# Rearrangements in a perceiver block: b2 on VectorE, biased exponentials, a token sum in halves, transpositions between expert products, and the transposed context from ScalarE's queue

**Profiler page.** One profiled execution on the slowest core, in us unless ns is written; L12 is line 12 of the kernel. 1 busy time (PEld: TensorE's weight loads), 2 busy tenths in 40 slices (PEclk: granted clock), 3 DMA queues, 4 the chain that ended last, 5 costly groups with the idle time before them and its releaser, 6 DMA issues.

```text
span 122.1 us, 2320 instructions; the slowest of 8 cores (118.8 to 122.1 us)
## 1 busy us (share of the span) xinstructions
PE 114.1 (93%) x970; PEld 78.9 (65%) x970; DVE 48.0 (39%) x111; ACT 34.5 (28%) x75; POOL 27.2 (22%) x49
## 2 busy tenths in 40 slices
PE   5989998999999999999999998899999899999950
PEld 2358977889688888888789984557454233455610
DVE  0305445275958762124010004277536584120033
ACT  4007132467477652523002110140014000305000
POOL 6300001909699318000000001201300410000001
PEclk9999999999999999999999999999999999888885
DMA  0799999999810008998799985999989999300000
GB/s 21 110 308 292 315 293 230 169 356 419 332 65 0 0 3 311 309 284 306 231 338 359 268 343 172 284 338 284 284 213 259 386 386 365 145 0 0 5 0 11
DMA packets 4730, 26.86 MB, mean 220 GB/s; under 512 B 712, under 2 KB 1968, under 8 KB 3312
## 3 DMA queue, kind: packets, MB, share of 16 engines
q1 hardware_dynamic: 4720, 26.72, 70.3%
HBM read 26.68 MB, written 0.03 MB: 219 GB/s over the span
## 4 chain that ended last, share of the span: by engine, by line
PE 56%; issue 24%; DVE 7%; DMA 5%; POOL 5%; ACT 1%; POOLq 0%; SPq 0%; DVEq 0%
PE B L440 5%; PE A L412 5%; DMA Wq<-in_Wq 5%; PE A L413 5%; PE A L414 5%; PE C L362 4%; PE C L363 4%; PE C L364 4%; PE B L357 3%; PE C L399 3%; PE A L362 3%; PE A L363 2%; PE A L364 2%; PE C L487 2%; POOL rstd L1050 2%
## 5 line engine op out<-in xcount | busy, mean ns | idle before, releaser
L357 PE MATMUL B<-warm 128*128 128x512 bf16 x55 | 16.7, 440 | 1.3 <-POOL warm L1061 1.3
L1050 POOL TENSOR_TENSOR rstd<-mv,pw 64x1 f32<-64x1 f32 (+1 forms) x6 | 3.3, 544 | 64.4 <-DVE mv L840 37.5
L1079 POOL TENSOR_SCALAR X<-X,rowinv 128x1024 f32<-128x1024 f32 x8 | 9.0, 1124 | 24.6 <-DVE rowinv L899 24.6
L893 DVE TENSOR_TENSOR PT_lo<-B,PT_hi 128x512 fp32r<-128x512 f32 x16 | 10.2, 680 | 7.1 <-ACT PT_hi L712 7.1
L883 DVE TENSOR_REDUCE negmax<-A 128x1 f32<-128x1024 f32 x8 | 9.7, 1218 | 5.9 <-PE A L414 5.9
L412 PE MATMUL A<-ctxT_hi,qp_hi 128*128 128x512 f32 x28 | 11.6, 414 | 0.3 <-DVE qp_lo L875 0.3
L413 PE MATMUL A<-ctxT_lo,qp_hi 128*128 128x512 f32 x28 | 11.0, 392 | 0.0
L414 PE MATMUL A<-ctxT_hi,qp_lo 128*128 128x512 f32 x28 | 11.0, 391 | 0.0
L712 ACT ACTIVATE PT_hi<-B 128x512 fp32r<-128x512 f32 x16 | 8.7, 599 | 7.5 <-PE B L440 7.5
L357 PEld LDWEIGHTS B<-warm 128*128 128x128 bf16 x55 | 5.3, 107 | 8.2 <-issue 3.0
L741 ACT ACTIVATE X<-A,negmax 128x1024 f32<-128x1024 f32 x8 | 9.0, 1120 | 4.1 <-DVE negmax L883 4.1
(11 more groups left out here) (150 smaller groups left out, 174.5 us busy)
## 6 DMA issues: line engine op xcount, KB each, us to landing
W<-in_W SPq DMA_DIRECT2D x8, 2048.0 KB, 17.2
self_w<-in_self_w SPq DMA_DIRECT2D x1, 1536.0 KB, 24.9
ctx_raw<-in_ctx SPq DMA_DIRECT2D x2, 512.0 KB, 14.6
Wv<-in_Wv SPq DMA_DIRECT2D x1, 1024.0 KB, 19.2
Wo<-in_Wo SPq DMA_DIRECT2D x1, 1024.0 KB, 21.6
b1bc<-in_b SPq DMA_DIRECT2D x8, 128.0 KB, 16.5
Wq<-in_Wq SPq DMA_DIRECT2D x2, 256.0 KB, 6.5
WkT<-in_WkT SPq DMA_DIRECT2D x2, 256.0 KB, 6.9
```

What stands on the lines that cost most here:

```text
L357: mm(free, warm[:, 0:P], warm[:, 0:free.shape[1]], start=True, stop=True)
L893: nc.vector.tensor_tensor(PT_lo[g][:, w, r, :], B[:, b, :].rearrange("p (j n) -> p j n", n=P), f(PT_hi[g][:, w, r, :]), sub).then_inc(lo_o ...
```

**Old kernel.**

| | before |
|---|---|
| time, median of 3 | 123.47 us (122.71 to 123.78) |
| the profiled execution: its time, its span | 124.28 us, 122.1 us |
| spans of the 8 cores | 118.8 to 122.1 us |
| mean granted clock, cores 0 to 3, cores 4 to 7 | 0.986, 0.963 (medians) |
| PE, DVE, ACT, POOL busy | 114.1, 48.0, 34.5, 27.2 us |
| DMA in the slice from 3.05 to 6.1 us | 0.7 of 16 engines, 110 GB/s |
| DMA in the slice from 6.1 to 9.2 us | 0.9 of 16 engines, 308 GB/s |
| first conversion of the transposed context | from 10.28 us, ScalarE |

**Computes.**

```python
x = x + xattn(_layernorm(x), ctx)            # softmax(q k^T / 8) v, then Wo, bo
x = x + attn(_layernorm(x))                  # (softmax(q k^T / 16) + rel_bias) v, layernorm with gamma, beta
x = x + ffn(_layernorm(x))
# ffn: y = x + layernorm(causal attention of x)
logits = flat @ gate_W
topv, topi = jax.lax.top_k(logits, K)
w = jax.nn.softmax(topv, axis=-1)
combine = jnp.sum(jax.nn.one_hot(topi, E, dtype=flat.dtype) * w[..., None], axis=1)
h = jax.nn.relu(jnp.einsum('nd,edf->enf', flat, W1) + b1[:, None, :])
eo = jnp.einsum('enf,efd->end', h, W2) + b2[:, None, :]
moe = jnp.einsum('ne,end->nd', combine, eo)
out = y + layernorm(moe.reshape(b, t, d), ln2_g, ln2_b)
```

**Modification.** The transposed context is loaded by ScalarE's queue at the start. The scale of the self-attention goes into the copy of the queries; the exponentials of the first half of the heads take the negated row maximum as bias and read PSUM, in four instructions, while the second half is shifted by VectorE as before; VectorE writes both parts of Vblk. b2 is no longer a product that starts the expert sums: it is loaded broadcast to the partitions, and VectorE adds its weighted sum. The weights of the tokens (`gate_weights`) are made by four products of 128 rows, one `hidden` earlier. The transpositions of set 1 stand between the two outputs of set 0. The last weighting, the token sum and the statistics go in two halves of 128 columns. The counts of `keep_warm` change with it.

```diff
@@ loads, SyncE
-            for i in range(2):
-                w = slice(i * BANK // 2, (i + 1) * BANK // 2)
-                load(ctxT_raw[:, 0, :, w], a["ctxT"][0][:, :, w], in_ctxT[i])
-            load(ctxT_raw[:, 1, :, :], a["ctxT"][1], in_ctxT[2])
...
-            load(b2[:, :], a["b2"], in_small)
...
+            for e in range(NE):
+                load(b2bc[(e % ES) * OWN:(e % ES + 1) * OWN, e // ES, :], a["b2"][e].partition_broadcast(OWN), in_b2)
             load_set(W2, "W2", 1, in_W2)
@@ TensorE
-                keep_warm(4, B[:, 0, :])
+                keep_warm(2, B[:, 0, :])
...
-            keep_warm(4, A[:, 3, :])
+            keep_warm(11, A[:, 3, :], BANK // 2)
...
-                                  W2[s][:, h, e, i, :], start=False, stop=(ft == FT - 1), skip_group_check=True)
+                                  W2[s][:, h, e, i, :], start=(ft == 0), stop=(ft == FT - 1), skip_group_check=True)
...
-                mm(CHOSEN, const("tokenrep")[0:OWN, :], cw[:, :], start=True, stop=True).then_inc(cwx_mm, 1)
-
-            for s in reversed(range(NSET)):
-                pe.wait_ge((mv_ok, vb_v)[s], (5, 2)[s])
-                if s == 1:
-                    pe.wait_ge(vb_a, 2)
                 for e in range(ES):
-                    mm(C[e * OWN:(e + 1) * OWN, s, 0:D],
-                       ident[0:NE, s * ES + e:s * ES + e + 1].broadcast_to([NE, OWN]), b2[:, :],
-                       start=True, stop=False, skip_group_check=True)
-            keep_warm(2, A[:, 3, :])
+                    own = slice(e * OWN, (e + 1) * OWN)
+                    last = mm(CHOSEN[own, :], const("tokenrep")[:, own], cw[:, :], start=True, stop=True,
+                              skip_group_check=True)
+                last.then_inc(cwx_mm, 1)
...
             hidden(0, 1)
+            gate_weights()
             hidden(1, 0)
             hidden_T(0, 0)
-            gate_weights()
             hidden_T(0, 1)
             hidden(1, 1)
             expert_out(0, 0)
-            expert_out(0, 1)
             hidden_T(1, 0)
             hidden_T(1, 1)
+            expert_out(0, 1)
             expert_out(1, 0)
             expert_out(1, 1)
-            pe.wait_ge(eo_ok[1], 1)
-            mm(A[0:OWN, 0, 0:D], const("tokensel"), eo[:, 1, :], start=True, stop=True).then_inc(moe_mm, 1)
+            for h in range(2):
+                pe.wait_ge(eo_ok[1], h + 1)
+                mm(A[0:OWN, h, 0:P], const("tokensel"), eo[:, 1, h * P:(h + 1) * P], start=True,
+                   stop=True).then_inc(moe_mm, 1)
@@ ScalarE
+            for i in range(2):
+                w = slice(i * BANK // 2, (i + 1) * BANK // 2)
+                act.dma_start(ctxT_raw[:, 0, :, w], a["ctxT"][0][:, :, w]).then_inc(in_ctxT[i], 16)
+            act.dma_start(ctxT_raw[:, 1, :, :], a["ctxT"][1]).then_inc(in_ctxT[2], 16)
             rows_T(0, NQ)
...
-                for h in range(2):
-                    act.wait_ge(sshift_ok, 2 * s + h + 1)
-                    rows = E[0:2 * nq, 2 * h:2 * h + 2, :]
-                    nc.scalar.activation(rows, rows, ACT.Exp, scale=SSCALE).then_inc(sexp_ok, 1)
+                act.wait_ge(smax_ok, s + 1)
+                for i in range(2):
+                    for c in range(2):
+                        w = slice(c * NQ, (c + 1) * NQ)
+                        last = nc.scalar.activation(E[0:2 * nq, i, w], A[0:2 * nq, i, w], ACT.Exp,
+                                                    bias=nm[0:2 * nq, i, c:c + 1])
+                last.then_inc(sexp_ok, 1)
+                act.wait_ge(sshift_ok, s + 1)
+                nc.scalar.activation(E[0:2 * nq, 2:4, :], E[0:2 * nq, 2:4, :], ACT.Exp).then_inc(sexp_ok, 1)
...
-                    copy(eo[:, 0, :], C[:, 0, 0:D], cwcol[:, 0:1]).then_inc(eo_ok[0], 1)
@@ VectorE
+            link(nc.vector.tensor_scalar(b2sum[:, :], b2bc[:, 1, :], cwcol[:, 1:2], None, ALU.mult))
+            link(nc.vector.scalar_tensor_tensor(out=b2sum[:, :], in0=b2bc[:, 0, :], scalar=cwcol[:, 0:1],
+                                                in1=b2sum[:, :], op0=ALU.mult, op1=ALU.add))
+            dve.wait_ge(eo_mm, 1)
+            weighted(0, slice(0, D), b2sum[:, :], C[:, 0, 0:D]).then_inc(eo_ok[0], 1)
             dve.wait_ge(eo_ok[0], 1)
             dve.wait_ge(eo_mm, 2)
-            nc.vector.scalar_tensor_tensor(out=eo[:, 1, :], in0=C[:, 1, 0:D], scalar=cwcol[:, 1:2], in1=eo[:, 0, :],
-                                           op0=ALU.mult, op1=ALU.add).then_inc(eo_ok[1], 1)
-            dve.wait_ge(moe_mm, 1)
-            statistics(A[0:OWN, 0, 0:D])
+            for h in range(2):
+                w = slice(h * P, (h + 1) * P)
+                weighted(1, w, eo[:, 0, w], C[:, 1, w]).then_inc(eo_ok[1], 1)
+            half_statistics((A[0:OWN, 0, 0:P], A[0:OWN, 1, 0:P]), ((moe_mm, 1), (moe_mm, 2)))
```

More of the change, by code:

```diff
@@ L94, in perceiver_block @@
         gate = sb(ctx, "gate", [P, KD, NE])
-        b2 = sb(ctx, "b2", [NE, D])
         biasT = sb(ctx, "biasT", [P, NPAIR, NQ])
@@ L107, in perceiver_block @@
         topf = sb(ctx, "topf", [OWN, 8])
-        cw = sb(ctx, "cw", [OWN, NE])
+        cw = sb(ctx, "cw", [P, NE])
         cwm = sb(ctx, "cwm", [P, NSET, ES])
@@ L148, in perceiver_block @@
         b1bc = sb(rb, "b1bc", [P, NSET, FF])
+        b2bc = sb(rb, "b2bc", [P, NSET, D])
+        b2sum = sb(rb, "b2sum", [P, D])
         hid = sb(rb, "hid", [P, NSET, FF])
@@ L175, in perceiver_block @@
         in_b1 = sem("in_b1")
+        in_b2 = sem("in_b2")
         in_W1 = [[sem(f"in_W1_{s}_{h}") for h in range(2)] for s in range(NSET)]
@@ L225, in perceiver_block @@
         kblk_ok = sem("kblk_ok")
-        vb_a = sem("vb_a")
-        vb_v = sem("vb_v")
+        vb_ok = sem("vb_ok")
+        smax_ok = sem("smax_ok")
         sc_mm = sem("sc_mm")
@@ L241, in perceiver_block @@
         gexp_ok = sem("gexp_ok")
+        cw_zero = sem("cw_zero")
         cw_ok = sem("cw_ok")
@@ L598, in bias_product @@
                 if half == 0:
-                    pe.wait_ge(in_small, 48)
-                    pe.wait_ge(vb_a, 1)
-                    pe.wait_ge(vb_v, 1)
+                    pe.wait_ge(in_small, 32)
+                    pe.wait_ge(vb_ok, 2)
                 for i in (2 * half, 2 * half + 1):
@@ L610, in self_out @@
                 nq = queries_of(s)
-                pe.wait_ge(vb_a, s + 1)
-                pe.wait_ge(vb_v, s + 1)
+                pe.wait_ge(vb_ok, 2 * (s + 1))
                 for h in range(2):
@@ L795, in _ @@
                 act.wait_ge(sq_mm, s + 1)
[L796 to L800, removed]
-                for h in range(2):
-                    act.wait_ge(sshift_ok, 2 * s + h + 1)
-                    rows = E[0:2 * nq, 2 * h:2 * h + 2, :]
-                    nc.scalar.activation(rows, rows, ACT.Exp, scale=SSCALE).then_inc(sexp_ok, 1)
+                copy(qT[:, :, 0:nq], B[:, 1, 0:KD * nq].rearrange("p (c q) -> p c q", c=KD), SSCALE).then_inc(qT_ok, 1)
+                act.wait_ge(smax_ok, s + 1)
[7 more added lines that the diff above has]
+                nc.scalar.activation(E[0:2 * nq, 2:4, :], E[0:2 * nq, 2:4, :], ACT.Exp).then_inc(sexp_ok, 1)
                 act.wait_ge(str_mm, 2 * s + 1)
@@ L811, in _ @@
             for s in range(NSET):
-                if s == 1:
-                    act.wait_ge(eo_mm, 1)
-                    act.wait_ge(cwcol_ok, 1)
-                    copy(eo[:, 0, :], C[:, 0, 0:D], cwcol[:, 0:1]).then_inc(eo_ok[0], 1)
                 for h in range(2):
@@ L840, in statistics, with half_statistics @@
                 nc.vector.bn_aggr(mv[0:n, 0:2], stats[0:n, 6:15]).then_inc(mv_ok, 1)
+                norms[0] += 1
+            def half_statistics(halves, ready):
+                n = halves[0].shape[0]
+                for d in range(KD):
+                    dve.wait_ge(*ready[d])
+                    link(nc.vector.bn_stats(stats[0:n, 6 * d:6 * (d + 1)], halves[d]))
+                nc.vector.bn_aggr(mv[0:n, 0:2], stats[0:n, 0:15]).then_inc(mv_ok, 1)
                 norms[0] += 1
@@ L938, in _ @@
             heads_out(1, 1)
[L941 to L945, removed]
+            half_statistics(OUT_HALF, ((wo_mm, 1), (wo_mm, 1)))
             nc.vector.tensor_copy(x1[:, P:D], OUT_HALF[1]).then_inc(x1_ok, 1)
@@ L959, in self_attention @@
                     sc = A[0:2 * nq, w, 0:P].rearrange("p i (c j) -> p i c j", c=2)
-                    link(nc.vector.tensor_reduce(out=nm[0:2 * nq, w, :], in_=sc, axis=AX_X, op=ALU.max))
+                    row_maxima = nc.vector.tensor_reduce(out=nm[0:2 * nq, w, :], in_=sc, axis=AX_X, op=ALU.max,
+                                                         negate=True)
+                    if h == 0:
+                        row_maxima.then_inc(smax_ok, 1)
+                        continue
+                    link(row_maxima)
                     nc.vector.tensor_tensor(E[0:2 * nq, w, :].rearrange("p i (c j) -> p i c j", c=2), sc,
```

(35 more changed lines are left out.)

**Estimate beforehand.** TensorE was taken to bound both places where the change acts, head and rear. Gains of 0.4, 0.4 and 0.3 less costs of 0.2 and 0.3 gave 0.6 us, thus 122.8 us, range 121.2 to 124.4.

**Effect.** Slower: a run takes 0.92% more time than it did.

| | before | changed |
|---|---|---|
| median of 22 runs | 124.04 us (122.55 to 125.08) | 125.37 us (123.77 to 136.62) |
| ratio to before, 95% interval | 1 | 1.0092 (1.0046 to 1.0137) |
| profiled execution: time, span | 124.28, 122.1 us | 123.77, 121.2 us |
| first scores, mean of 8 cores | 10.78 us | 13.89 us |
| end of the last VectorE operation, mean | 118.90 us | 118.50 us |

The kernel became slower by 0.9%. The profiled execution of the changed kernel is the fastest of its 22, so its span must not be set against the one of before; its stages can be, on cores with the same granted clock.

The account below looks back on a forecast made before the run.

Parts of the forecast that it names:

- The charge: Head: the transposed context now moves beside Wq and WkT instead of behind them, charged 0.3 us.
- strongest way to slower: Head: 256 KB of context pass ahead of Wq at 110 GB/s, costing 2.3 us instead of 0.3, giving 124.8 us.
- The premise: Head: the transposed context isn't waited for, so loading it from another queue gains nothing.
- two self-attentions, exponentials with a bias: Self-attention: first half straight from PSUM, only the second shifted; exponentials end 0.2 us earlier, twice, so 0.4 gained.
- `hidden` stage with the new selection products: Experts: the four small selection products cost about 0.2 us more than the one before.
- `expert_out` stage, transpositions inside: Experts: a product behind the transpositions removes about 0.4 us of TensorE's wait for ScalarE.
- end, token sum in halves: End: halves of weighting, token sum and statistics overlap; 0.3 us gained, as statistics of 128 columns still take 0.30.
- the b2 products and their replacement: Experts: b2 products lie under VectorE's normalization and give nothing; their VectorE replacement hides under the second set.
- The clock of the rear: Rear: granted clock of 0.81 left as it is; longer or shorter warming could move where it falls.

**Why the prediction was wrong.**

The kernel became 0.9% slower (125.37 us against 124.04); 122.8 us, a gain, had been forecast, with a range up to 124.4. The forecast started from a median of three executions, 123.47 us (0.6 off it is 122.9, not 122.8); over 22 the kernel before takes 124.04.

**The head, which decided it.** The prediction said that the transposed context isn't waited for, so that another queue gains nothing, and charged 0.3 us, without a source, for its passing beside Wq and WkT. The charge is the step that failed. The move cost 3.1 us at the first scores, TensorE's first products with the context (mean of the cores 13.89 us against 10.78). ScalarE has nothing to wait for at the start and issues 256 KB of context from 0.73 us, ahead of Wq at 1.35, and 256 KB more from about 1.4, ahead of WkT at 2.00. On the slowest core x, 64 KB, took 3.6 us from issue to landing instead of 2.2. The first part of Wq took 7.1 us instead of 4.85 (means of the cores), and the query products, x with Wq, started 2.0 us later. That is the main cause of the outcome: with only these three loads put back on SyncE's queue the same kernel took 121.75 us against 123.77 for the kernel before beside it, ratio 0.977 (interval 0.970 to 0.985), and with only these loads moved the kernel before took 127.88 us (125.74 to 129.25) instead of 123.77.

The prediction had this as its strongest way to slower, 256 KB of context ahead of Wq at 2.3 us, and gave 124.8 us for it. As a price of the load that was right: Wq landed 2.25 us later. That its time also comes near the measured one is partly luck: the head lost more than it says (3.1 us), and the rear gained more. The trace of before argued for that price: the DMA engines were 0.7 busy from 3.05 to 6.1 us, at 110 GB/s, while the first 256 KB of Wq were on their way. Loads issued there from a second queue had little idle room. The Trainium skill, "DMA: Bandwidth & Descriptors", section "Issuing engines are not separate DMA queues", says that loads of several issuing engines run on the same 16 DMA engines and interleave, and that only issue time is saved. The traces agree: x, issued at 0.73 us in both kernels, landed 1.4 us later on the slowest core with the second queue in use.

The premise, that the context isn't waited for, was read from the slowest core and holds on that core alone. On the seven others of the kernel before ScalarE's conversions waited for the context, 0.2 to 1.5 us in all, and on five of them the first scores waited behind them. The timeline of core 7 of the kernel before:

```profile
9.63 0.72 ACT L712 ACTIVATE ctxT_hi<-ctxT_raw 128x256 fp32r<-128x256 f32 x2 [0.95 <-DMA ctxT_raw<-in_ctxT]
...
10.65 0.36 PE L426 MATMUL A<-ctxT_hi,qp_hi 128*128 128x256 f32 x1 [0.39 <-DVE ctxT_lo L869]
```

In the changed kernel no core waits for it. So the move had something to gain on most cores, and what it took from x, Wq and WkT was more.

**A second price that the prediction left out.** The prediction priced the wait, not what TensorE does behind it. The 16 query products took 1.12 us on seven of eight cores, against 0.69 on six of eight before; the first absorption, the four products of the queries with WkT, took 1.06 to 1.23 on seven cores, against 0.68 to 0.71 on seven of eight before. On the slowest core the granted clock shows 1.00 from 7 to 8 us, 0.54 from 8 to 9, and 0.50, the level of 1.2 GHz, from 9 to 14; TensorE had been busy 0.12 us of the microsecond from 7 to 8 and 0.14 of the next. With products of zeros filling the waits, the durations returned to 0.69 and 0.71 and the first scores came 1.3 us earlier, at equally late loads.

**The rear, where the gain was twice what was forecast.** For these steps two cores are compared that both show a granted clock of 1.00 through the stages (core 1 of each profile; minus is a gain):

| step | forecast | measured |
|---|---|---|
| two self-attentions, exponentials with a bias | -0.4 us | -0.87 (9.72 to 9.28, 10.52 to 10.09) |
| `hidden` stage with the new selection products | +0.2 | -0.40 (8.53 to 8.13) |
| `expert_out` stage, transpositions inside | -0.4 | -0.42 (8.67 to 8.25) |
| end, token sum in halves | -0.3 | -0.15 (3.18 to 3.03) |
| sum | -0.9 | -1.84 |

The steps were sound in kind except one. The selection products, which make the weights of the tokens and were charged 0.2 us, cost nothing visible: they now stand between two `hidden` products instead of between two groups of transpositions, and all eight transpositions go through together. In the self-attention the gain per layer was priced at half of what it is: the second exponential ends 2.20 us after the start of the scores instead of 2.64. The prediction added up ScalarE's instructions, four small ones and a large one. On core 1 VectorE's chain ahead of the large one, two maxima and now one subtraction, ends at 83.49 us, the large one starts at 83.54, and the four small ones end only at 83.67, so they overlap; what went is one subtraction of 0.42 us. The halves at the end were overrated: the weighting went from 0.48 to 0.61 us for its two halves, the token sum from 0.62 to 0.66 and the statistics from 0.42 to 0.61. That the b2 products and their replacement don't matter held: VectorE's two operations for b2 ended at 109.20 us, and it then waited 3.21 us for TensorE.

**The clock of the rear.** The prediction left it alone. In the profile of before cores 4 to 7 showed 0.81 from 104 us on and three of the other cores between 0.54 and 0.69 from 97 to 100; in that of the changed kernel all eight showed 1.00 from 97 to 112 us. That makes the rear of that one execution look 3.6 us better (3.20 later at its start, 0.40 earlier at its end), of which 1.84 are the shorter work. Whether the longer warming ahead of the experts brings the rest, or only the chance of the execution, was not tried: the profiles of the four experiments show 0.81 on no core, on two or on four. The dip from 97 to 100 us stands in that one profile alone: none of the other five has it, and one of these, with only the context's loads moved, has the rear of before.

So the sum at a granted clock of 1.00 is 3.2 - 1.84 = 1.4 us slower; 1.3 lie between the medians and 1.1 by the ratio. That they agree is no proof, as the clock of the rear differs between executions.

**What to carry to other kernels.**

A load that is needed later than others should not be given a queue of its own at the start without a look at what it passes: here it didn't run in free time but ahead of, or between, the loads that were needed first, and the queue it left brought the loads behind it forward (the second part of Wq from 4.53 to 2.63 us); that these then competed as well is likely but not shown by a run of its own. Whether a load is waited for has to be read on every core, not on the slowest alone. Look at the DMA engines' busy share in the slice where the first needed load is on its way before moving anything there. And price a wait of TensorE at the head with the slower products that follow it, not by its length alone; where the wait can't go, products of zeros through the whole wait can bring that part back (1.3 us at the first scores here, though no gain in the time could be told from none).

**What the hardware showed that was not expected.**

- A second queue can be held up as well as hold up the first. With the context issued by ScalarE only after x had landed (from 2.88 us), its last 512 KB took 13.2 us to land on the slowest core instead of 7.1, and the kernel took 127.14 us, although the first parts of Wq and WkT were on time.
- In five of the eight cores of the changed kernel the granted clock is shown as 1.00 from 6 to 16 us while the query products took 1.12 us instead of 0.69. The duration of a known group of products told the speed where the recorded clock didn't.
- The level of 0.81 can hold for two of a die's four cores: with the context back on SyncE's queue cores 6 and 7 showed 0.81 from 104 to 117 us, and cores 4 and 5 1.00 from 104 to 112; from the statistics after the cross-attention to the end cores 6 and 7 took 43.8 and 43.7 us, cores 4 and 5 41.4. The Trainium skill, "TensorE: Matmul & The Clock Gate", Part 1, describes a limiter that takes a whole die to 13/16, which is 0.81; the level agrees, its reach over the whole die doesn't, and the measurement decides.
- ScalarE's table load moves behind the loads that it issues: it began at 0.72 us before, at 2.91 with the context on this queue, and at 4.87 with the wait for x, where the first copy then came at 6.16 (5.77 before). At 2.91 it cost nothing: it ended at 4.19, and the first copy came at 6.62, behind x.
